# One channel of the normalised tokens replaced by a constant, in a convolution, attention and expert kernel

### Which function is being tuned?

```python
# x is 8 images of 64 channels, 56 x 56
x = x + conv_ref(gn(x), weight, A_w, se_w1, se_w2)   # 3x3 conv, gated by a sigmoid of two small convs
t = to_tokens(x)                                     # 3136 tokens of 64 channels
t = t + attn_ref(ln(t), W_qkv, W_out, b_out)         # 4 heads of 32; softmax of k over the tokens
t = t + moe(ln(t), router_w, w1, b1, w2, b2)         # 8 experts, top 2
# attn_ref:
k = softmax(k, axis=tokens); context = einsum('bhld,bhle->bhde', k, v)
out = einsum('bhde,bhld->bhle', context, q)
# moe, for each expert e:
h = gelu(tokens @ w1[e] + b1[e]); y = h @ w2[e] + b2[e]; out = out + combine[:, e:e+1] * y
# ln(t) = (t - mean over the 64 channels) / sqrt(variance + eps), with no scale and no offset
```

### What does the change do?

Channel 0 of every normalised token is no longer written: it holds the constant 2^14, set once. The weights that read the tokens are rewritten once so that the other 63 channels give the same products. This is done by a matrix `drop` on TensorE in the prologue, and the weight row of channel 0 is then free. In the expert weights that row carries the first bias, so the Gelu has no bias operand. In the low part of the key weights it carries minus the key maximum, written once per image by way of a small matmul and a VectorE copy. In the product of tokens and exponentials, channel 0 gives the softmax denominator, read out by one more column of the value weights. The shift matmuls, the sums on GpSimd and the four denominator matmuls are gone.

```diff
-EXP_SUMS = 2 * NCK - 1
+KC = 2.0 ** 14
...
-        ones16 = sb("ones16", [P, TL], BF16)
+        ones16 = sb("ones16", [P, 1], BF16)
...
+        drop, drop_t, bias_row = hid[0][:, 0:P], hid[0][:, P:2 * P], hid[1][:, 0:P]
+        b1_diag = [hg[n][:, 0:P] for n in range(NP)]
...
+            g.memset(bias_row, 0.0).then_inc(pool_ready, 1)
+            g.memset(xln[:, :, 0:1], KC).then_inc(pool_ready, 1)
...
-                else:
-
-                    pool.wait_ge(exp_summed, (a.n + 1) * EXP_SUMS)
...
-            def sum_keys(a):
-
-                step = Chain(pool, exp_summed, a.n * EXP_SUMS)
-                for n in range(1, 2 * NCK):
-
-                    pool.wait_ge(exp_done, a.n * 2 * NCK + n + 1)
-                    step(g.tensor_tensor(exp_sum[:], expk[0][:] if n == 1 else exp_sum[:], expk[n % 3][:], ALU.add))
...
-                if a is not None:
-                    sum_keys(a)
...
-                        act.wait_ge(exp_summed, a.n * EXP_SUMS + max(n - 3, 1))
+                        act.wait_ge(key_summed, a.n * 2 * NCK + n - 2)
...
-                    s.activation(hid[j % 2][:], pz[j % 2][:, 0:CK], ACT.Gelu, bias=b1_sb[:, j // 2:j // 2 + 1],
+                    s.activation(hid[j % 2][:], pz[j % 2][:, 0:CK], ACT.Gelu,
...
+            def prepare_drop():
+
+
+                dve.wait_ge(all_loaded, 32)
+                dve.wait_ge(pool_ready, POOL_SETS)
+                prep(v.tensor_scalar(drop_t, ident_sb, 1.0, None, ALU.mult))
+                for o in (0, C):
+                    prep(v.tensor_scalar(drop_row[:, 0:1], ident_sb[:, o:o + 1], -63.0, None, ALU.mult))
+                    prep(v.scalar_tensor_tensor(out=drop_t[:, o:o + 1], in0=centre_sb[:, o:o + 1], scalar=64.0,
+                                                in1=drop_row[:, 0:1], op0=ALU.mult, op1=ALU.add))
+                    prep(v.memset(bias_row[:, o:o + 1], TS / KC))
+                prep(v.tensor_tensor(drop_row[:, 0:1], ident_sb[:, 0:1], ident_sb[:, C:C + 1], ALU.add))
+                prep(v.tensor_scalar(drop_row[:, 1:2], drop_row[:, 0:1], -64.0, None, ALU.mult))
+                prep(v.tensor_scalar(wv_sum[:, HID:HID + 1], drop_row[:, 0:1], 1.0 / KC, None, ALU.mult))
+                prep(v.tensor_scalar(drop_row[:, 0:1], drop_row[:, 0:1], 64.0, None, ALU.mult))
+                prep(v.scalar_tensor_tensor(out=drop, in0=centre_sb, scalar=drop_row[:, 0:1], in1=ident_sb,
+                                            op0=ALU.mult, op1=ALU.add))
+                prep(v.scalar_tensor_tensor(out=drop, in0=ident_sb, scalar=drop_row[:, 1:2], in1=drop,
+                                            op0=ALU.mult, op1=ALU.add))
+                for n in range(NP):
+                    prep(v.tensor_scalar(b1_diag[n], ident_sb, b1_sb[:, n:n + 1], None, ALU.mult))
+
+                v.memset(mark[:], 0.0).then_inc(drop_ready, 1)
+
             def prepare_all():
 
 
-                dve.wait_ge(all_loaded, 32)
-                for w in (wk32, wr32, w1_32, b2_32):
-                    prep(v.tensor_scalar(w, w, WS, None, ALU.mult))
+                dve.wait_ge(drop_mm, 1)
+                w1_flat = w1_32.rearrange("p n f -> p (n f)")
+                prep(v.tensor_scalar(w1_flat, pt[0][:, 0:E * FF], WS, None, ALU.mult))
+                prep(v.tensor_scalar(wk32, pt[1][:, 0:HID], WS, None, ALU.mult))
+                prep(v.tensor_copy(wv_sum[:, 0:HID], pt[1][:, HID:2 * HID]))
+                prep(v.tensor_scalar(wr32, pt[1][:, 2 * HID:2 * HID + E], WS, None, ALU.mult))
+                prep(v.tensor_scalar(b2_32, b2_32, WS, None, ALU.mult))
...
+                prep(v.tensor_copy(drop_row[:, 0:1], wqT_sb[:, 0:1]))
+                prep(v.tensor_scalar(wqT_sb, wqT_sb, drop_row[:, 0:1], None, ALU.subtract))
...
-                    prep(v.tensor_scalar(tokid[half, :], ident_sb[half, half], YS / TS, None, ALU.mult))
+                    prep(v.tensor_scalar(tokid[half, :], drop_t[half, half], YS / TS, None, ALU.mult))
...
-                v.tensor_tensor(xln[:, t, :], xc[:, t, :], bc(root[:, t], C), ALU.mult).then_inc(ln_norm, 1)
+                v.tensor_tensor(xln[:, t, 1:C], xc[:, t, 1:C], bc(root[:, t], C - 1), ALU.mult).then_inc(ln_norm, 1)
...
-                v.tensor_scalar(nd16[:], ident_sb, kmax_all[:, 0:1], -1.0, ALU.mult, ALU.mult).then_inc(nd_ready, 1)
+                v.tensor_scalar(nd16[:], ident_sb, kmax_all[:, 0:1], -1.0 / KC, ALU.mult, ALU.mult).then_inc(nd_ready, 1)
+
+                dve.wait_ge(nd_mm, a.n + 1)
+                v.tensor_copy(wk16[0:1, 1, :], pc[0][0:1, 2 * HID:3 * HID]).then_inc(nd_done, 1)
 
             def key_sum(a):
 
-                dve.wait_ge(g_all, a.n + 1)
+                dve.wait_ge(key_summed, (a.n + 1) * 2 * NCK)
                 v.tensor_copy(g_sb[:], pc[0][:, 0:HID]).then_inc(g_done, 1)
...
                         low_parts(c)
+                        prepare_drop()
                         prepare_all()
...
+            def drop_channel():
+
+                mm(pt[0][:, 0:E * FF], drop, w1_32.rearrange("p n f -> p (n f)"), start=True, stop=False,
+                   skip_group_check=True)
+                for n in range(NP):
+                    mm(pt[0][:, n * 2 * FF:(n + 1) * 2 * FF], bias_row, b1_diag[n], start=False,
+                       stop=(n == NP - 1), skip_group_check=True)
+                for n, (w, cols) in enumerate(((wk32, HID), (wv_sb, HID), (wr32, E))):
+                    last = mm(pt[1][:, n * HID:n * HID + cols], drop, w, start=True, stop=True)
+                last.then_inc(drop_mm, 1)
...
                                   expk[n % 3][:, q, :], start=(n == 0 and q < 2), stop=(n == 2 * NCK - 1 and q >= 2))
-                    if n == 2 * NCK - 1:
-                        last.then_inc(g_all, 1)
-
-                def products(n):
-                    if n < 2:
+                    last.then_inc(key_summed, 1)
+
+                def products(n, part):
+                    if part == 0 and n < 2:
 
                         pe.wait_ge(k_red, (a.n * 2 + 1) * NCK + 3 + n)
-                    else:
+                    elif part == 0:
 
                         pe.wait_ge(exp_done, a.n * 2 * NCK + n - 1)
                     for q in range(NQ):
-                        for part in range(2):
-                            mm(pt[n % 2][0:TL, q * HID:(q + 1) * HID],
-                               split1[:, n * CK + q * TL:n * CK + (q + 1) * TL], wk16[:, part, :],
-                               start=(q == 0 and part == 0), stop=False, skip_group_check=True)
-
-                def shift(n):
-                    mm(pt[n % 2][0:TL, :], ones16[:], nd16[:].unsqueeze(1).to_broadcast([P, NQ, P]),
-                       start=False, stop=True, skip_group_check=True).then_inc(kt_mm, 1)
-
-                products(0)
-                products(1)
+                        last = mm(pt[n % 2][0:TL, q * HID:(q + 1) * HID],
+                                  split1[:, n * CK + q * TL:n * CK + (q + 1) * TL], wk16[:, part, :],
+                                  start=(q == 0 and part == 0), stop=(part == 1), skip_group_check=True)
+                    if part == 1:
+                        last.then_inc(kt_mm, 1)
+
+                def shift():
+                    mm(pc[0][0:1, 2 * HID:3 * HID], ones16[:], nd16[:], start=True, stop=True).then_inc(nd_mm, 1)
+
+                products(0, 0)
+                products(1, 0)
                 meanwhile()
 
                 pe.wait_ge(nd_ready, a.n + 1)
+                shift()
+
+                pe.wait_ge(nd_done, a.n + 1)
                 for n in range(2 * NCK):
                     if n >= 2:
-                        products(n)
-                    shift(n)
+                        products(n, 0)
+                    products(n, 1)
...
-                pe.wait_ge(exp_summed, (a.n + 1) * EXP_SUMS)
-                for q in range(NQ):
-                    mm(pt[0][:, HID:HID + 1], exp_sum[:, q, :], ones_tap[0:TL, 0:1], start=(q == 0), stop=(q == NQ - 1))
-
                 pe.wait_ge(g_done, a.n + 1)
-                mm(pt[0][:, 0:HID], g_sb[:], wv_sb, start=True, stop=True).then_inc(c_mm, 1)
+                mm(pt[0][:, 0:HID + 1], g_sb[:], wv_sum[:], start=True, stop=True).then_inc(c_mm, 1)
...
+                        pe.wait_ge(drop_ready, 1)
+                        drop_channel()
                     conv(c, 0, {9: lambda: se_planes(c, 1)})
```

More of the change, by code:

```diff
@@ L79 @@
 GNW = 448
-POOL_SETS = 7
+POOL_SETS = 9
 CONV_PACK = [("aw", TAPS), ("wconv", TAPS * C), ("wse1", TAPS * SE), ("pairavg", P)]
@@ L219, in build @@
         expk = [sb(f"expk{i}", [TL, NQ, HID]) for i in range(3)]
-        exp_sum = sb("exp_sum", [TL, NQ, HID])
         g_sb = sb("g_sb", [P, HID])
+        drop_row = sb("drop_row", [P, 2])
+        wv_sum = sb("wv_sum", [P, HID + 1])
         rden = sb("rden", [P, 1])
@@ L291, in build @@
         exp_done = sem("exp_done")
-        exp_summed = sem("exp_summed")
-        g_all = sem("g_all")
+        key_summed = sem("key_summed")
```

(4 more changed lines are left out.)

### Where does the old version spend its time?

How to read it: one execution, slowest core, us unless ns; L and a number is a source line. 1 busy time by engine, 2 the same in 40 slices (tenths; PEclk the granted TensorE clock), 3 DMA queues, 4 the chain that set the end, 5 groups by cost and what they waited for, 6 DMA issues and landing times.

```text
span 862.0 us, 19525 instructions
## 1 busy us (share of the span) xinstructions
PE 702.0 (81%) x7200; PEld 429.8 (50%) x7200; DVE 528.3 (61%) x1159; ACT 459.6 (53%) x779; POOL 320.3 (37%) x433
## 2 busy tenths in 40 slices
PE   0566696989888987989888987989888988995695
PEld 0243464545645554655645554645645555553342
DVE  7626456765686466765676466665676467544653
ACT  0324364566574646556574656556564656555352
POOL 5134724453245325343245325353245324333000
PEclk9996899999998999999998999899998899897698
DMA  6350205010510123110510114110510100100011
GB/s 164 78 118 1 41 6 114 2 41 2 119 39 2 40 45 78 40 41 2 119 38 2 40 36 86 40 41 2 119 36 5 40 8 1 39 2 1 0 39 38
DMA packets 6516, 36.71 MB, mean 43 GB/s; under 512 B 1504, under 2 KB 1504, under 8 KB 5392
## 3 DMA queue, kind: packets, MB, share of 16 engines
q1 hardware_dynamic: 5136, 28.96, 15.8%
q0 software_dynamic: 1280, 6.42, 3.2%
HBM read 21.19 MB, written 6.42 MB: 32 GB/s over the span
## 4 chain that ended last, share of the span: by engine, by line
PE 49%; DVE 24%; ACT 10%; issue 9%; POOL 4%; SPq 2%; DMA 1%; DVEq 0%; ACTq 0%; POOLq 0%
PE pz L1230 9%; PE py L1210 5%; PE pc L1210 5%; ACT split L569 3%; PE pt L1085 3%; PE pc L1040 3%; DVE hg L925 2%; PE pc L1071 2%; DVE ss L778 2%; PE pt L1001 2%; PE pc L1237 2%; SPq L385 2%; PE pb L1237 2%; PE pt L1060 1%; PE pc L1049 1%
## 5 line engine op out<-in xcount | busy, mean ns | idle before, releaser
L611 ACT ACTIVATE hid<-pz,all 128x392 f32<-128x392 f32 x256 | 147.0, 589 | 126.4 <-PE pz L1230 126.2
L1230 PE MATMUL pz<-split,w 128*128 128x392 f16 x512 | 138.9, 355 | 40.4 <-DVE hg L925 40.4
L460 POOL TENSOR_TENSOR split_tok<-xln,split_tok 98x512 f16<-98x512 f32 x64 | 73.2, 1171 | 150.8 <-ACT split_tok L560 150.8
L925 DVE TENSOR_TENSOR hg<-pb,hid 128x392 f32<-128x392 f32 x128 | 72.2, 564 | 59.4 <-ACT hid L611 56.7
L925 DVE TENSOR_TENSOR hg<-pc,hid 128x392 f32<-128x392 f32 x128 | 72.2, 564 | 32.4 <-ACT hid L611 31.2
L1230 PEld LDWEIGHTS pz<-split,w 128*128 128x128 f16 x512 | 37.0, 102 | 98.3 <-DVE hg L925 67.9
L453 POOL TENSOR_TENSOR res<-res,cg 128x392 f32<-128x392 f32 x32 | 31.5, 1018 | 113.5 <-DVE cg L865 113.5
L433 POOL TENSOR_TENSOR xp<-xf,xp 64x784 f16<-64x784 f32 x30 | 49.2, 1647 | 56.1 <-ACT xp L522 56.1
L1210 PE MATMUL pc<-hg,all 128*64 128x392 f32 x256 | 61.0, 558 | 11.0 <-DVE hg L925 11.0
L579 ACT ACTIVATE expk<-pt 98x512 f32<-98x512 f32 x64 | 37.4, 597 | 53.3 <-PE pt L1090 53.3
L443 POOL TENSOR_TENSOR exp_sum<-exp_sum,expk 98x512 f32<-98x512 f32 x48 | 60.9, 1269 | 10.1 <-ACT expk L579 7.2
(11 more groups left out here) (183 smaller groups left out, 1429.5 us busy)
## 6 DMA issues: line engine op xcount, KB each, us to landing
xf<-in_x SPq DMA_DIRECT2D x16, 784.0 KB, 8.9
res<-in_x SPq DMA_DIRECT2D x16, 392.0 KB, 11.7
out_y<-t POOLq DMA_DIRECT2D x16, 392.0 KB, 4.5
xs<-xp SPq DMA_DIRECT2D x8, 420.5 KB, 3.9
xs<-xp SPq DMA_DIRECT2D x8, 413.2 KB, 5.4
zsh<-zpad SPq DMA_DIRECT2D x72, 12.7 KB
all<-in_pack SPq DMA_DIRECT2D x1, 907.5 KB, 13.1
all<-in_pack SPq DMA_DIRECT2D x1, 544.0 KB, 13.8
```

Source lines behind the costliest of these rows:

```text
L460: g.tensor_tensor(split_tok[:, t, C:P], xln[:, t, :], split_tok[:, t, 0:C], ALU.subtract).then_inc(done, 1)
L611: s.activation(hid[j % 2][:], pz[j % 2][:, 0:CK], ACT.Gelu, bias=b1_sb[:, j // 2:j // 2 + 1], scale=1.0 / (TS * WS)).then_inc(h_act, 1)
L925: v.tensor_tensor(hg[j % 4][:], pw[j % 2][:, 0:CK], hid[j % 2][:], ALU.mult).then_inc(hg_ready, 1)
L1230: last = mm(pz[j % 2][:, 0:CK], w1_16[:, part, p, :], split2[m.par][:, o:o + CK], start=(part == 0), stop=(part == 1))
```

### How long did it take before?

| | before |
|---|---|
| median of 3 runs | 863.51 us (862.79 to 871.02) |
| span of the profiled execution | 862.0 us |
| TensorE busy | 702.0 us (81%) |
| VectorE busy | 528.3 us (61%) |
| ScalarE busy | 459.6 us (53%) |
| GpSimd busy | 320.3 us (37%) |
| share of the chain that ended last: TensorE, VectorE, ScalarE, issue, GpSimd | 49%, 24%, 10%, 9%, 4% |

### Faster or slower?

Run time went down by 4.6%.

The changed kernel takes 826.3 us (median of 4 runs, 824.47 to 830.06) against 863.3 us: a ratio of 0.9544, with a 95% interval of 0.9492 to 0.9595. The profiled execution spans 828.2 us against 862.0 us; it is the slowest of the four, so that the traces show 33.8 of the 37.0 us between the medians.

The account below looks back on a forecast made before the run. It took each image's stages, about 97 us, to follow one another on TensorE, stopped by VectorE in the key stage. Savings of 31 us over the images against 8 us of added prologue gave 841 us, range 834 to 850.

Parts of the forecast that it names:

- the sums hold up the group norm: Group norm beside GpSimd's key sums: four small operations lose 3.5 us together; without sums, hidden tiles arrive 3.4 us sooner.
- With the sum's matmuls that is 4.2 us per image: Key stage, six images: hidden tiles 3.4 us sooner, plus the removed denominator matmuls, save 4.2 us per image.
- the denominator's matmuls: TensorE matmuls that sum the denominator, removed: 1.02 us busy, 0.85 us in the chain.
- the shift matmuls and the round trip: Key stage: eight shifts per image removed, 0.22 us each; added TensorE, VectorE, TensorE trip costs about what products' part cost before.
- the first image: First image, without experts beside it: put at 3 us saved.
- the prologue: Weights' preparation waits for a TensorE product, tap copies start near 50 us instead of 42.00, gates wait: cost 8 us.
- the last image: Last image, without a group norm beside it: put at 2.6 us saved.
- strongest way to the other side: Slow small operations have another cause than the sums, and the round trip delays every image's statistics fully: about 864 us.

### Why was the prediction right in direction and too small?

The forecast was 841 us, between 834 and 850 us; the kernel takes 826.3 us. The main cause of the outcome is the removal of GpSimd's sums of the exponentials, 56 additions of 1.27 us. Taken out of the kernel before by themselves, they brought it from 865.1 to 833.0 us; put back into the changed kernel by themselves, they brought it to 860.0 us. In the terms below, "the six images" are the six times that one image is in the experts, the next one in its keys and a third in its group norm; the times are those of the two traces, which span 862.0 and 828.2 us.

**Right: the sums hold up the group norm.** The forecast took 3.5 us per image of held operations from the trace, and expected the hidden tiles of the experts, the outputs of the Gelu, 3.4 us sooner. The chain of single-column operations of the group norm fell from 6.51 to 3.28 us, 3.2 us, and the matmul behind TensorE's standstill began 13.0 instead of 16.7 us after the key maximum's diagonal, 3.6 us sooner. With the sums put back into the changed kernel the chain took 6.7 to 6.8 us in those images. The Trainium skill, "SBUF — State Buffer", section "Who interferes with whom", says that a VectorE instruction with two SBUF inputs contends with a GpSimd instruction that reads SBUF, and that one with a single input outside the 2-port modes does not. This case's trace agrees with both: beside one sum a two-input operation took 0.83 us and ended with it, while two one-input operations took 0.15 us.

**The step that failed: "With the sum's matmuls that is 4.2 us per image".** It is the term of the six images, 25 us in the forecast and 43.0 us in the traces, 7.2 us per image. The wait was counted as idle time, but not what TensorE's clock does behind it. Before, TensorE stood still 3.2 us in the middle of the second expert chunk; its mean granted clock over that chunk was 0.65 to 0.86, and it ran a part of it at 1.2 GHz (a clock of 0.50 from 376.2 to 379.6 us, where the standstill had ended at 374.4 us). After, with 0.67 us of standstill, the clock was 1.00. Filling the standstill of the kernel before with 19 unused matmuls, which shortened no wait, brought 13.6 us (865.1 to 851.5 us), and the stretches with the standstill and behind it fell by 14.7 us. Without that part the six images gained 28.3 us, 4.7 us each, near the 4.2 us forecast. The Trainium skill, "TensorE: Matmul & The Clock Gate", section "Terms", puts the penalty at about the throttled time times (1 - K/N), K/N being the share of clock pulses let through; at half the clock that is half of the throttled time. The trace agrees where TensorE works through that time: in the chunk of the fourth key stage it had the lower clock for 3.4 us, an estimate of 1.7 us by that page, and the filler gave back 1.6 us. Over the six images, 34.1 us at the lower clock, the same estimate gives 17.1 us against 14.7 us measured; in 2.5 us of that time TensorE was idle anyway. The sign was in the trace before the forecast: a pair of matmuls took 0.51 us at 374.39 us, an equal pair 0.77 us at 376.09 us.

That 14.7 us is also the distance from 841 to 826.3 us is chance. The other terms missed too, some up and some down, and the profiled execution of the changed kernel is 3.8 us above the median.

**Right: the denominator's matmuls.** Forecast at 0.85 us per image in the chain. With the clock at 1.00 in both, the stretch that held them took 38.7 us in the six images with them and 33.0 us without, 0.95 us each; with a bias operand given to the changed kernel's Gelu too, as the kernel before has it, 33.3 us, 0.89 us each.

**In part right: the shift matmuls and the round trip.** The forecast named eight shifts of 0.22 us per image, 1.8 us, but its sum went by VectorE alone, with the new round trip TensorE, VectorE, TensorE at no net cost and the group norm's average 0.7 us sooner. The key loop became 1.2 us shorter. VectorE waits 0.87 us for the small matmul of the maximum, which delays the group norm's statistics by 1.2 us, but the average is ready in time for its place in the key loop; its copy came 7.11 us after the key maximum's diagonal instead of 7.52 us, 0.4 us sooner.

**Missed: the first image.** Its stretch from the key maximum to the first expert, without experts beside it, was forecast 3 us shorter and measured 0.1 us longer. With the sums alone removed from the kernel before, its prologue left as it was, this stretch did fall, from 70.1 to 66.7 us, and the scaled image came 10.7 us after the key maximum's diagonal instead of 14.0 us. In the changed kernel the chain of small operations was as short (3.0 us), but its start came 10.4 us after the diagonal instead of 7.7 us, so that the scaled image came after 13.4 us, only 0.6 us sooner than before. TensorE's clock was 0.50 in the first ten microseconds of the stretch, where it had been 0.87, and 0.52 in the third ten, where it had been 0.68. So the late start goes together with a slower TensorE. Whether the clock took the whole gain was not tested, nor why it stayed low there longer.

**Right in mechanism, too small: the prologue.** Forecast 8 us longer, measured 10.3 us. The tap copies (of 9 x 392 elements; the convolution's gates are built from them) stand behind the weights' preparation on VectorE and began at 50.07 instead of 42.00 us, 8.1 us later, as forecast. The gate matmuls behind them then met a slow TensorE. Windows of the changed kernel:

```profile
50.00:60.00 10.00, 3.64 (x42) 1.97 (x38) 2.27 (x6) 0.00 (x0) 0.00 (x0) 0.98 0.11 11
60.70:66.10 5.40, 5.40 (x16) 1.62 (x16) 1.70 (x3) 1.49 (x3) 2.02 (x2) 0.50 1.00 225
```

TensorE was idle for most of the first window and then did the 16 gate matmuls in 5.4 us at a clock of 0.50. In the kernel before the same 16 took from 52.6 to 55.8 us, 3.2 us, at 1.00: those are the missing 2.2 us. The size differs from run to run: with the same prologue and the sums or the Gelu's bias put back, the prologue took 89.4 us instead of 90.4 us.

**Right: the last image.** Its keys, with no group norm beside them, were forecast 2.6 us shorter and measured 2.1 us shorter.

**The Gelu's bias,** which the forecast gave no price, had none that shows in the time: the Gelu went from 589 to 499 ns, 21 us of ScalarE's busy time over 256 of them, yet the stretches from first to last Gelu of the third and the fourth expert chunk took 59.1 and 78.3 us in seven images before, 58.7 and 78.6 us after, and with a bias operand put back alone the kernel took 827.0 us.

The forecast's strongest way to the other side, slow small operations that had another cause than the sums, did not occur: with the sums removed alone, none of them was slow.

### What carries over to other kernels?

When an engine waits in the middle of a stream of TensorE work, price the wait twice: the idle time, and the work behind it at the lower clock. The granted clock of the stretch and the durations of equal matmuls at both clocks show the second part; here it was 14.7 us beside six standstills of 3.2 us. Work on GpSimd that looks free, because GpSimd has time, can sit on the critical path through VectorE: compare the ends of slow small VectorE operations with those of the GpSimd instructions beside them. Busy time taken from an engine that waits for another one is worth nothing: 21 us of ScalarE were worth no measurable time here. Busy time that holds up an engine on the critical path is worth much: 71 us of GpSimd were worth 32 us.

### What did the runs show of the hardware?

- A VectorE operation on one column with two tensor inputs takes 0.16 to 0.22 us alone and 0.50 to 1.20 us when it starts inside a GpSimd addition of 98 x 512 elements. In the kernel before this met 28 such operations, and each ended 15 to 17 ns after the addition. With one input it takes 0.15 us in both cases.
- 19 matmuls whose result is never read made the kernel before 13.6 us faster by keeping the granted clock at 1.00 instead of 0.65 to 0.86.
- A Gelu of 128 x 392 takes 499 ns without a bias operand and 590 ns with a column as bias. The Trainium skill, "ScalarE: Activation LUTs", section "What ACT_TABLE_LOAD costs", states about 93 ns for each such operand; the trace agrees with 91 ns.
